# An adaLN block with mixture-of-experts: layout of the routing tables, form of the one-hot positions, place of one projection

**Profiler page.** How to read it: one execution, slowest core, us unless ns; L and a number is a source line. 1 busy time by engine, 2 the same in 40 slices (tenths; PEclk the granted TensorE clock), 3 DMA queues, 4 the chain that set the end, 5 groups by cost and what they waited for, 6 DMA issues and landing times.

```text
span 890.4 us, 11769 instructions
## 1 busy us (share of the span) xinstructions
PE 703.5 (79%) x2530; PEld 429.0 (48%) x2531; DVE 637.7 (72%) x1220; ACT 409.5 (46%) x1025; POOL 598.1 (67%) x668
## 2 busy tenths in 40 slices
PE   3898799889878898798997770249999999999800
PEld 2354365446454565464554560126665656556500
DVE  3599979999999999999999859952222222222368
ACT  3695544658545666466663310513333333333342
POOL 6676757868878779688786810445777777778600
PEclk9998999999999899999998875559999999999955
DMA  5534326648447566473464639321222222223287
GB/s 145 187 74 92 72 47 170 138 96 229 96 101 213 110 171 144 97 187 74 122 139 95 165 123 350 118 82 61 85 86 88 82 84 84 80 82 88 67 316 261
DMA packets 67613, 113.54 MB, mean 128 GB/s; under 512 B 8880, under 2 KB 46768, under 8 KB 67568
## 3 DMA queue, kind: packets, MB, share of 16 engines
q0 software_dynamic: 16656, 53.75, 26.8%
q1 hardware_dynamic: 48800, 59.27, 19.7%
q10 hardware_dynamic: 2112, 0.01, 0.1%
HBM read 48.66 MB, written 31.33 MB: 90 GB/s over the span
## 4 chain that ended last, share of the span: by engine, by line
PE 40%; DVE 19%; POOL 17%; issue 11%; DMA 10%; ACT 1%; DVEq 1%; SPq 0%; POOLq 0%; ACTq 0%
PE ps L707 16%; PE ps L723 7%; DMA position_heads<-egu 7%; POOL position_heads L1444 5%; POOL egu L1436 4%; PE ps L522 4%; PE ps L595 4%; POOL head_parts L1458 4%; PE ps L604 3%; DVE egu L1096 2%; PE ps L699 2%; PE ps L715 2%; DVE trig L1318 2%; POOL position_heads L1452 2%; DVE ps L1105 2%
## 5 line engine op out<-in xcount | busy, mean ns | idle before, releaser
L1444 POOL TENSOR_TENSOR position_heads<-egu,rotor_tables 128x1024 f32<-128x1024 f32 x64 | 139.6, 2182 | 46.7 <-DVE egu L1096 41.8
L522 PE MATMUL ps<-attention_weights,head_parts 128*128 128x256 f32 x512 | 134.4, 410 | 33.4 <-DVE xr_and_h L1049 27.8
L595 PE MATMUL ps<-egu,attention_weights 128*128 128x512 f32 x256 | 132.0, 640 | 35.5 <-DVE turns L1056 34.2
L707 PE MATMUL ps<-egu,xgT 128*128 x316 | 152.5, 605 | 2.6 <-issue 1.2
L1365 DVE TENSOR_TENSOR head_parts<-head_parts,ps 128x256 f32<-128x256 f32 x79 | 33.3, 421 | 145.3 <-ACT head_parts L951 145.3
L522 PEld LDWEIGHTS ps<-attention_weights,head_parts 128*128 128x128 f32 x512 | 100.7, 205 | 50.2 <-DVE xr_and_h L1049 30.0
L604 PE MATMUL ps<-egu,attention_weights 128*128 128x512 f32 x256 | 124.6, 611 | 0.0
L1458 POOL TENSOR_TENSOR head_parts<-position_heads 128x512 f32<-128x512 f32 x63 | 96.1, 1526 | 20.2 <-DMA position_heads<-egu 20.2
L1436 POOL TENSOR_TENSOR egu<-egu,rotor_tables 128x512 f32<-128x512 f32 x64 | 77.3, 1207 | 30.8 <-ACT egu L805 27.9
L1552 POOL DMA_INDIRECT y_scratch<-xr_and_h,row_indices x79 | 79.2, 1002 | 25.4 <-issue 20.2
L951 ACT ACTIVATE head_parts<-ps 128x256 f32<-128x256 f32 x79 | 30.3, 383 | 143.0 <-PE ps L707 143.0
(11 more groups left out here) (199 smaller groups left out, 1303.6 us busy)
## 6 DMA issues: line engine op xcount, KB each, us to landing
position_heads<-egu POOLq DMA_DIRECT2D x63, 512.0 KB, 4.6
y_scratch<-xgT SPq DMA_DIRECT2D x8, 1024.0 KB, 6.7
egu<-y_scratch SPq DMA_DIRECT2D x16, 512.0 KB, 7.8
xa<-in_L_attn_x_dram SPq DMA_DIRECT2D x8, 512.0 KB, 3.9
xr_and_h<-in_L_attn_x_dram SPq DMA_DIRECT2D x8, 512.0 KB, 4.4
x_scratch<-xr_and_h SPq DMA_DIRECT2D x8, 512.0 KB, 4.2
egu<-in_L_ffn_gate_w_dram SPq DMA_DIRECT2D x16, 256.0 KB, 7.7
egu<-in_L_ffn_up_w_dram SPq DMA_DIRECT2D x16, 256.0 KB, 7.6
```

Source lines behind the costliest of these rows:

```text
L522: last = nc.tensor.matmul(ps[:, WO + q // 2, (q % 2) * D:(q % 2 + 1) * D], mixed[:, u % 4, q * P:(q + 1) * P], wo[:, cb, :], start=(cb == ...
L595: last = nc.tensor.matmul(ps[:, U, :], wk[:, k, cb * P:(cb + 1) * P], hT[:, g % 2, k, :], start=(k == 0), stop=(k == KT - 1))
L707: last = nc.tensor.matmul(ps[:, 2 + (s - 1) % 2, :], xgT[:, k, (s - 1) % 4, :], egu_v[:, ds(e, 1), k, :], start=(k == 0), stop=(k == KT - 1))
L1444: gp.tensor_tensor(heads_p[:, s, :, :].rearrange("p r (par i) -> p r par i", par=2), sums_p[:, s, :, :].unsqueeze(2).to_broadcast([P, 2, 2 ...
```

**Starting point.**

| | us |
|---|---|
| median of 3 runs | 892.63 |
| lowest, highest | 890.92, 893.62 |
| the profiled execution's own time | 892.16 |
| its span in the profile | 890.4 |
| PE busy | 703.5 (79%) |
| DVE busy | 637.7 (72%) |
| POOL busy | 598.1 (67%) |
| ACT busy | 409.5 (46%) |

**Reference program.**

```python
def _L0_ffn_ref(x, router_w, gate_w, up_w, down_w):
    E, K, CF = 16, 2, 1.25
    B, S, D = x.shape                       # 4, 1024, 256
    xf = x.reshape(-1, D)
    T = B * S
    capacity = max(1, math.ceil(T * K / E * CF))
    logits = xf @ router_w
    probs = jax.nn.softmax(logits, axis=-1)
    w, idx = lax.top_k(probs, K)
    oh = jax.nn.one_hot(idx, E, dtype=w.dtype)
    rank = jnp.cumsum(oh, axis=0) - oh
    myrank = jnp.sum(rank * oh, axis=-1)
    keep = myrank < capacity
    w = jnp.where(keep, w, 0.0)
    ...  # rows are dispatched to experts by slot
    hidden = jax.nn.silu(gate) * up
    out = jnp.einsum('ech,ehd->ecd', hidden, down_w)
    out = out * wbuf[:, :, None]
    ...  # and added back to their tokens

h = _layernorm(x) * (1 + ca) + sa
x = x + ga * _L0_attn_ref(h, Wk, Wv, Wo, gate, freqs)
h = _layernorm(x) * (1 + cb) + sb
x = x + gb * _L0_ffn_ref(h, router_w, gate_w, up_w, down_w)
```

**Modification.** The logits, the masks and the work tables are laid out with the row tiles innermost (expert by tile) where the tiles were outside; the choices (`ohe`) had this layout in memory before and were written and read through a transposed view. Reductions over experts go through a transposed view now. In each chunk, the eight `tensor_scalar` operations that wrote one-hot positions become two `tensor_tensor` operations over four row tiles each. The last group's correction is issued ahead of the projections of its last four units. Cut to its core:

```diff
-        logits = sb("logits", [P, NT, E])
+        logits_e = sb("logits", [P, E, NT])
+        logits = logits_e[:, :, :].rearrange("p e n -> p n e")
-        eqt = vf[:, 0:2 * NE].rearrange("p (k n e) -> p k n e", k=2, n=NT)
-        lmask = vf[:, 2 * NE:3 * NE].rearrange("p (n e) -> p n e", n=NT)
+        eqt = vf[:, 0:2 * NE].rearrange("p (k e n) -> p k e n", k=2, n=NT)
+        lmask = vf[:, 2 * NE:3 * NE].rearrange("p (e n) -> p e n", n=NT)
         ohe = oh_flat[:, 2:2 + 2 * NE].rearrange("p (k e n) -> p k e n", k=2, e=E)
-        oh = ohe.rearrange("p k e n -> p k n e")
-        expo = r_t[:, :].rearrange("p (n e) -> p n e", n=NT)
+        expo = r_t[:, :].rearrange("p (e n) -> p e n", n=NT)
...
+            def project_fix(g):
+                for q in range(Q // 2):
+                    for k in range(KT):
+                        nc.tensor.matmul(ps[:, WO, q * D:(q + 1) * D], hT[:, g % 2, k, HW + q * P:HW + (q + 1) * P],
+                                         fix[:, k, :], start=False, stop=False, skip_group_check=True)
...
-                    for q in range(Q // 2):
-                        for k in range(KT):
-                            nc.tensor.matmul(ps[:, WO, q * D:(q + 1) * D], hT[:, g % 2, k, HW + q * P:HW + (q + 1) * P],
-                                             fix[:, k, :], start=False, stop=False, skip_group_check=True)
+                    if g < NG - 1:
+                        project_fix(g)
...
+            project_fix(NG - 1)
             project_out(NU - 4)
             project_out(NU - 3)
...
                 for s in range(8):
-                    wait(pe, pos_done, i * 8 + s + 1)
+                    if s % 4 == 0:
+                        wait(pe, pos_done, i * 2 + s // 4 + 1)
...
             def over_e(ap):
-                return ap.unsqueeze(2).to_broadcast([P, NT, E])
+                return ap.unsqueeze(1).to_broadcast([P, E, NT])
+            def of_tile(ap):
+                return ap.rearrange("p e n -> p n e")
...
-            e_row = e16.unsqueeze(1).to_broadcast([P, NT, E])
-            src = logits[:, :, :]
+            e_row = e16.unsqueeze(2).to_broadcast([P, E, NT])
+            src = logits_e[:, :, :]
             for k in range(2):
-                step_(v.tensor_reduce(m1[:, k, :], src, AX.X, ALU.max))
+                step_(v.tensor_reduce(m1[:, k, :], of_tile(src), AX.X, ALU.max))
                 step_(v.tensor_tensor(eqt[:, k, :, :], src, over_e(m1[:, k, :]), ALU.is_equal))
                 step_(v.tensor_tensor(eqt[:, k, :, :], eqt[:, k, :, :], e_row, ALU.mult))
-                step_(v.tensor_reduce(first[:, :], eqt[:, k, :, :], AX.X, ALU.max))
-                step_(v.tensor_tensor(oh[:, k, :, :], eqt[:, k, :, :], over_e(first[:, :]), ALU.is_equal))
+                step_(v.tensor_reduce(first[:, :], of_tile(eqt[:, k, :, :]), AX.X, ALU.max))
+                step_(v.tensor_tensor(ohe[:, k, :, :], eqt[:, k, :, :], over_e(first[:, :]), ALU.is_equal))
                 if k == 0:
-                    step_(v.scalar_tensor_tensor(lmask, oh[:, k, :, :], NEG, src, ALU.mult, ALU.add))
+                    step_(v.scalar_tensor_tensor(lmask, ohe[:, k, :, :], NEG, src, ALU.mult, ALU.add))
...
-            step_(v.tensor_tensor(eqt, oh, ps[:, A:A + 2, :].rearrange("p k (e n) -> p k n e", n=NT), ALU.mult))
+            step_(v.tensor_tensor(eqt, ohe, ps[:, A:A + 2, :].rearrange("p k (e n) -> p k e n", n=NT), ALU.mult))
-            step_(v.tensor_reduce(rsel[:, :, :], eqt, AX.X, ALU.add))
+            step_(v.tensor_reduce(rsel[:, :, :], eqt.rearrange("p k e n -> p k n e"), AX.X, ALU.add))
-            v.tensor_tensor(eqt, oh, aoff[:, :, :].unsqueeze(2).to_broadcast([P, 2, NT, E]), ALU.mult).then_inc(rt, 1)
+            v.tensor_tensor(eqt, ohe, aoff[:, :, :].unsqueeze(3).to_broadcast([P, 2, E, NT]), ALU.mult).then_inc(rt, 1)
-            v.tensor_reduce(slot[:, :, :], eqt, AX.X, ALU.add).then_inc(rt, 1)
+            v.tensor_reduce(slot[:, :, :], eqt.rearrange("p k e n -> p k n e"), AX.X, ALU.add).then_inc(rt, 1)
...
             def hot_chunk(c, i):
-                for s in range(8):
-                    k, n = s // 4, s % 4
-                    if s == 0 and not isinstance(i, int):
-                        dve.wait_ge(map_mm, i - 1)
-                    v.tensor_scalar(pos_hot[:, c, s, :], iota_b, posf[:, k, ds(i * 4 + n, 1)], None,
-                                    ALU.is_equal).then_inc(pos_done, 1)
+                if not isinstance(i, int):
+                    dve.wait_ge(map_mm, i - 1)
+                for k in range(2):
+                    v.tensor_tensor(pos_hot[:, c, 4 * k:4 * k + 4, :], iota_b.unsqueeze(1).to_broadcast([P, 4, P]),
+                                    posf[:, k, ds(i * 4, 4)].unsqueeze(2).to_broadcast([P, 4, P]), ALU.is_equal).then_inc(pos_done, 1)
```

More of the change, by code:

```diff
@@ L1276, in _ @@
                                  ALU.add, ALU.mult).then_inc(rt_count, 1)
-            step_(v.tensor_tensor(expo, logits[:, :, :], over_e(m1[:, 0, :]), ALU.subtract))
+            step_(v.tensor_tensor(expo, logits_e[:, :, :], over_e(m1[:, 0, :]), ALU.subtract))
             v.tensor_tensor(m1[:, 1, :], m1[:, 1, :], m1[:, 0, :], ALU.subtract).then_inc(rt_exp_in, 1)
@@ L1350, in _ @@
             step_(v.tensor_scalar(keep[:, :, :], rsel[:, :, :], float(CAP), None, ALU.is_lt))
-            step_(v.tensor_reduce(zsum[:, :], expo, AX.X, ALU.add))
+            step_(v.tensor_reduce(zsum[:, :], of_tile(expo), AX.X, ALU.add))
             step_(v.reciprocal(wgt[:, 0, :], zsum[:, :]))
```

**Outcome.** The edit saved 0.59% of the run time.

| | before | after |
|---|---|---|
| median of 7 runs, us | 893.62 | 887.01 |
| lowest, highest | 890.92, 896.61 | 883.57, 891.93 |
| the profiled execution's own time | 892.16 | 888.37 |
| its span in the profile | 890.4 | 886.6 |

The ratio is 0.9941, with a 95% interval of 0.9915 to 0.9968: 5.3 us less (2.9 to 7.6). The kernel is faster by over 0.3%.

What follows compares the result with a forecast made beforehand. Between 509 and 584 us, VectorE's serial routing work and, before it, the last group's output projection on TensorE set the end. 1.7 + 3.4 + 1.3 + 0.3 - 1.0 - 0.3 = 5.4 us off 892.6 gives 887.2 us, range 884.3 to 889.8.

Steps and rivals of the forecast that it cites:

- The correction ahead of the last units: Last group's output projection: moving the 1.73 us fix projection ahead of the last two units, into TensorE's idle, saves 1.7 us.
- VectorE's sum of the last heads: Behind the last projections: the last unit's head sums are ready early enough not to take back the 1.7 us.
- The choices written and read in order: Routing tables: two one-hot writes save 3.4 us, two 1,024-element products 1.3 us, the mask 0.3 us.
- The strided reductions: Routing tables: four reductions of 512 and two of 1,024 now read with a stride; 1 us lost.
- both ends: Strided reductions in the tables: nothing lost if f32 is free, 2.5 us at the products' 0.6 ns an element.
- The way to a slower kernel: Strided reductions pay 1.7 us per 512 elements, 13.5 us in all; kernel about 900 us; slower given 0.03.
- The comparisons: Eight chunks: two comparisons replace eight, the stall stays or grows to the full 1.26 us; 0.3 us lost.
- The bounds: Eight chunks, the comparisons' range: between 1 us gained and 1.5 us lost.

**Why the prediction was right, and where a term was off.**

The main cause of the outcome is serial time taken off VectorE and TensorE between 509 and 584 us, ahead of the expert loop. In the traces that stretch and the first gather behind it shrank by 4.97 us: 2.12 us at the last projections, 2.38 us in the routing tables, 0.37 us in the eight chunks of one-hot positions, 0.15 us in the gather behind them (no more than it differs between kernels), with 0.05 us lost between the projections and the tables. The timed gain is 5.3 us (2.9 to 7.6); the medians are 893.62 and 887.01 us. With the correction moved alone, the layout changed alone and the comparisons merged alone, the sum of these stretches shrank by 2.19, 2.11 and 0.10 us, and the stretch that each part touches by 2.06, 2.36 and 0.38 us; the parts add up and do not need one another. The timed runs of the single parts (891.24, 889.74 and 892.37 us, beside 892.63 us for the kernel before over 25 runs) point the same way, but each interval includes no change. That a part alone makes the kernel faster is shown by its stretch, not by its time.

- **The correction ahead of the last units: 1.7 us predicted, 2.12 us measured.** The last group's correction was to leave the serial path for work that precedes TensorE's wait for GpSimd, and it did: TensorE's idle there fell from 5.63 to 4.00 us. That VectorE's sum of the last heads would not take the time back also held. The rest, 0.4 us, was not in the sum. The projection behind the wait took 2.96 us instead of 3.78 us. TensorE stood idle from 506 to 509 us in both kernels, with a mean granted clock of 0.65 of full speed there before and 1.00 (2.4 GHz) after; from the projection's start to 511 us the clock was 0.50 (1.2 GHz) before and 0.83 after. Part of that went again: from 511 to 513 us the clock stood at 0.50 in both kernels, from 513 to 515 us it was 0.82 before and 0.76 after, and the two projections behind took 3.82 us instead of 3.47 us, the correction left out. The size of this gain is uncertain by some tenths, as the same stretch took 9.78 to 10.05 us in the three kernels without the move (7.66 to 7.76 us in the three with it). That the shorter idle is what raised the clock fits all of them, but was not tested by itself.
- **The choices written and read in order: 5.0 us predicted, 5.0 us measured.** Two writes of the top-expert choices, strided before, fell from 2.38 to 0.69 us, two products that read them from 1.87 and 1.85 to 1.22 and 1.21 us, the mask from 1.01 to 0.69 us.
- **The strided reductions: 1.0 us predicted, 2.6 us measured.** This is the term that was most mis-sized. The new layout makes the reductions over experts read f32 with a stride. The prediction named both ends, free and the price of the strided products, and took a value nearer to free; the price was that of the products. Four reductions of 512 rose from 0.69 to 1.01 us, two of 1,024 from 1.22 to 1.87 us: 0.63 ns an element for f32 at a step of 128 bytes, as for bf16 at a step of 64 bytes. The same rows appear with the layout changed alone. So the layout kept 2.4 of its 5.0 us. The Trainium skill, SBUF — State Buffer, section Door 1: The DMA port swizzle, states that accesses within a 16-byte line run at full bandwidth and that each one that crosses to a new line pays, which allows a free stride of 4 f32 or 8 bf16 elements; both steps here are beyond that, and the trace agrees that they pay, 0.63 ns an element; from which step on was not tested. The way to a slower kernel, that f32 reductions would pay what the strided bf16 writes paid (3.3 ns an element), did not come about.
- **The comparisons: 0.3 us lost predicted, 0.37 us gained.** Two comparisons in place of eight were to leave the stall between the engines as it was, or longer. The mechanism held: VectorE stalls about 1 us a chunk against GpSimd's distance operation, and fewer, longer comparisons do not change that. (The bounds were added up too narrowly. By the figures of the prediction itself, a chunk's comparisons get up to 0.18 us shorter and the stall up to 0.26 us longer, which over eight chunks spans 1.4 us gained to 2.1 us lost and not 1 and 1.5 us; the result lies within both.) It was not foreseen that both comparisons would get through before GpSimd's long operation (1.28 us for the two) and that the stall would fall on the high part behind them (0.48 to 1.53 us), which leaves a chunk at 3.05 us against 3.09 us. That it is exclusion between the two engines and not a wait for data was shown in the changed kernel by copying the constant operand of the comparisons and that of the high parts to PSUM. Then each VectorE operation of the chunks has one SBUF operand, the chunk takes 1.98 us, GpSimd's operation is back at 1.25 us while running beside VectorE's, the eight chunks drop from 23.26 to 15.87 us, and the kernel takes 879.82 us, 0.9862 of before (0.9816 to 0.9907). The Trainium skill, SBUF — State Buffer, section Who interferes with whom, states that a VectorE instruction with two SBUF inputs contends with a GpSimd instruction that reads SBUF and one with a single SBUF input outside the two-port modes does not; the traces of the changed kernel with and without the PSUM operands agree on both halves. Which of the two operand moves gives how much was not separated. The old comparisons read one row of SBUF beside one number per partition and stalled too (one of the eight took 1.23 us instead of 0.24 us); why they did was not tested.

The sum came out close, 5.4 us predicted beside 4.97 us in the traces and 5.3 us timed. The mechanisms held, but that the total lies this close is in part luck: two terms were too small on the side of the gain (0.4 us at the projections, 0.7 us in the chunks) and one too small on the side of the loss (1.6 us in the reductions), and these nearly cancelled.

The whole stretch was on the path, and nothing in the expert loop took it back: from the second block's transposes to the end, the span took 295.9 us before and 296.7 us after, and between 295.5 and 298.5 us over the six profiled kernels (before, after, each part alone, and the one with PSUM operands). What makes that differ by up to 3 us was not looked into; it bears on the timed difference between single kernels and is larger than the chunk term.

**What to carry to other kernels.**

A layout change moves stride from some operations to others: list each access with its step, type and element count, and price the new strided ones with the rows of the old. Here 5.0 us of saving met 2.6 us of new cost. When VectorE and GpSimd run side by side, look for an operation whose longest record is far above its shortest, here by 1.0 us beside a GpSimd operation of 1.25 us; merging operations only moved that stall, while giving each two-operand VectorE operation one of its operands from PSUM took it away, and was worth more (7 us) than the change studied. Work moved ahead of a wait is worth its own time and, where TensorE's granted clock falls in the wait, a little more.

**What the runs showed of the hardware.**

- A bf16 write at a step of 64 bytes took 2.38 us for 512 elements where the contiguous one took 0.69 us: 3.3 ns more an element. A read at a step of 64 bytes (bf16) or 128 bytes (f32) took 0.63 ns more an element.
- The stall falls on one VectorE record and is not spread over those beside GpSimd's operation. Before the change, the group of the small comparisons (min/median/max ns) shows it in one record of a chunk:

```profile
L1318 DVE TENSOR_SCALAR trig<-abs_turns,pos_f x64: 238/241/1232, 560.0 to 582.7; 128x128 bf16<-128x128 bf16 x64
```

  After the change six of the eight high parts show it, and with PSUM operands none does:

```profile
L1332 DVE SCALAR_TENSOR_TENSOR xr_and_h<-head_parts,row_ids_of_tiles x8: 479/1525/1527, 558.1 to 578.3; 128x316 bf16<-128x316 f32 x8
```

```profile
L1337 DVE SCALAR_TENSOR_TENSOR xr_and_h<-head_parts,ps x8: 477/477/477, 554.1 to 568.0; 128x316 bf16<-128x316 f32 x8
```

- A comparison of 512 elements reading f32 from PSUM took 0.68 us, as long as one reading bf16 from SBUF, and a high part 0.48 us in either form; here the PSUM operand cost nothing.
